# Six products for four outputs in a width-3 convolution inside an eight-core layer kernel

## The chip, the cores and the metric

The kernel runs as one program on all 8 cores of one Trainium2 chip. Each core takes 1,024 of the 8,192 tokens (two sequences of 4,096) and all 4,096 features, and writes its own part of the output; the cores exchange nothing. The metric is the device time of the slowest core in microseconds. The engines are called PE (TensorE, matrix products; PEld is its weight load), DVE (VectorE), ACT (ScalarE), POOL (GpSimd) and SP (SyncE, which issues most DMAs).

## The reference

Cut to what matters (biases, all zero in the inputs, and shapes left out):

```python
xn = layernorm(x)                                  # 4096 features
h = conv1d(xn, conv_w, width=3, 'SAME')            # 4096 -> 3072 = q, k, v of 1024
q, k, v = split(h); qh, kh, vh = q @ wq, k @ wk, v @ wv      # 16 heads of 64
p = softmax(causal(qh * scale @ kh.T))             # in blocks of 128 tokens
s = (p @ vh) @ wo @ proj_w                         # back to 4096
scores = softmax(xn @ router_weight.T)             # 64 experts, top 8
g = silu(xn * sum(top8) + dense(top8) @ expert_bias)
out = x + s * g
```

The convolution is the bulk: 3 x 4096 x 3072 weights of 4 bytes (151 MB) are read by every core.

## The kernel before, in words

The convolution uses a short-filter scheme (Winograd's) that makes two neighbouring outputs from four products instead of six. Tokens are dealt into even and odd ones on the host, 512 columns each. Every 128-feature chunk of the input becomes four planes of 512 columns in bf16 (sums and differences of even and odd columns, in `vreg`), and every filter becomes four planes as well (2 w0, w0+w1+w2, w0-w1+w2, 2 w2).

Stages, in program order:

- Load and layer norm (lines 218 to 285). SP loads eight token tiles; DVE takes statistics (`ln_stats`, L239; `ln_var`, L246), ACT applies them (`ln_apply`). ACT's own queue loads small constants and the router weights `rw` (L223 to 228); `k_c1` is the token that all of these have landed.
- Transform (the loop at L361 over 32 chunks). PE transposes the chunk, ACT copies it out of PSUM, DVE makes three planes, POOL the fourth, PE does the router product of the chunk before and, three chunks behind, the products of convolution pass 0. One filter unit is prepared for every fourth chunk (L401).
- Passes (the loop at L546). 24 convolution passes of 128 output features, each of `UNITS` = 8 units of 4 chunks, with the query projection after pass 8 and the key projection after pass 16 (L288). `conv_unit` (L342) issues 16 matmuls of 512 columns a unit into one of two sets of four PSUM banks. `prep(n)` (L297) loads the unit's 768 KB of filters and makes the planes: one ACT copy of 1,024 columns and three DVE operations of 512. Unit n+2 (`LOOK` = 2) is prepared while PE is at unit n. There are `NF` = 3 load slots and `NU` = 3 plane slots.
- `evac_parts(p)` (L488) turns the four sums of a finished pass into the two outputs: one ACT operation and four DVE operations of 512 columns, kept in the list `drip`; one of them is issued behind each unit's `prep` of the next pass (L563). The result goes to one of nine slots `cvr`.
- The query projection ends with a store of the queries to HBM on SP's queue (L584), which is read back before attention (L598).
- V projection: its weights, `wo`, and `proj_w` are loaded through POOL's queue into the space of `vreg` behind the last units of pass 23 (L591 to 596), then 128 matmuls (L608). Attention over 16 half-blocks (L737) with `wo_group` every fourth. Tail: 32 pieces (L791), each with two products for the expert bias (`kg`), 16 for `proj_w` and two with a row of ones for the projection bias (L807), then DVE, ACT, POOL and a store.

Every engine works through its own queue in program order; a `wait` stands in that queue, so all that was issued behind it on that engine waits as well. All operations are issued by helpers: L201 is a matmul, L205 a transpose, L208 a `tensor_tensor` on DVE or POOL, L212 an `activation`, L70 a DMA.

Of the kernel before, what the change touches and what calls it, by code (L numbers as in the profile page):

```python
# [6 lines left out]
F32 = mybir.dt.float32  # L7
# [9 lines left out]
NF = 3  # L17
NU = 3
LOOK = 2
UNITS = 8  # L20

B_V = 0
B_F = 131072
B_U = B_F + NF * 6144
B_CV = B_U + NU * 4096
CVR = 9
B_KH = B_CV + CVR * 2048
B_TA = B_KH + 16384
# [49 lines left out]
def build_program():  # L78
# [24 lines left out]
    d_ones = din("ones2", [2, 128])  # L103
    d_out = nc.dram_tensor("out", [8, 128, D], F32, kind="ExternalOutput").ap()
    d_qh = nc.dram_tensor("qhs", [128, 8192], BF16, kind="Internal").ap()
    d_pbs = nc.dram_tensor("pbs", [2, 32, 128], BF16, kind="Internal").ap()

    with contextlib.ExitStack() as es:
# [40 lines left out]

        xn = f32v(B_V, 8 * D).rearrange("p (j f) -> p j f", j=8)  # L150
# [13 lines left out]
        esb = [f32v(B_KH + 4160 * i, 516) for i in range(2)]  # L164
        osb = [f32v(B_KH + 4160 * i + 2080, 516) for i in range(2)]
# [20 lines left out]
        ebv = bfv(B_U, D, 64)  # L186
        pbhl = AL[64:66, B_U // 2:B_U // 2 + D]
# [22 lines left out]
        def act(out, in_, func, *toks, bias=0.0, scale=1.0, accum=None, tok=True):  # L210
            if accum is None:
# [56 lines left out]
        k_xen = ln_apply(8, xe, r2, ln_coef(8, r2, k), 1)[0]  # L268
        ed = PS[:, 0:64].rearrange("p (c s) -> p c s", c=NCH)
# [6 lines left out]
        for i in range(8):  # L276
            j = (i % 2) * 4 + i // 2
            ln_stats(j, xn[:, j, :], all_r, k_x[j], 0, 2)
            if i:
                jp = ((i - 1) % 2) * 4 + (i - 1) // 2  # L280
                k_xn[jp] = ln_apply(jp, xn[:, jp, :], all_r, ln_coef(jp, all_r, k_sd), 4)
            k_sd = ln_var(j, all_r, ln_stats(j, xn[:, j, :], all_r, k_x[j], 2, 8))
            if i == 1:
                k_edge = act(t_edge[:], PS[:, 0:64], AF.Identity, k_ed)
# [5 lines left out]
                 [("conv", p) for p in range(17, 24)]  # L290
        stream = [(kind, p, g) for kind, p in passes for g in range(UNITS)]
        f_free = [[k_ed] for _ in range(NF)]
        u_free = [None] * NU
        s_free = [None, None]
        u_ready = [None] * len(stream)

        def prep(n):  # L297
# [29 lines left out]
        p_lg = bank(4)  # L327
# [559 lines left out]
```

How the kernel before makes its waits and increments, by code:

```python
    def wait(self, *toks):  # L48
        for t in toks:
            if t is None:
                continue
            s, v = t
            if self.got.get(s.h.name, 0) >= v:
                continue
            self.got[s.h.name] = v
            self.ops.append(lambda e, s=s, v=v: e.wait_ge(s.h, v))
# [1 line left out]
    def do(self, f, *toks, tok=False):  # L58
        self.wait(*toks)
        if not tok:
            self.ops.append(f)
            return None
        self.sem.n += 1
        self.ops.append(lambda e: f(e).then_inc(self.sem.h, 1))
        return (self.sem, self.sem.n)
# [1 line left out]
    def dma(self, sem, out, in_, *toks):  # L67
        self.wait(*toks)
        sem.n += 16
        self.ops.append(lambda e: e.dma_start(out=out, in_=in_).then_inc(sem.h, 16))
        return (sem, sem.n)
```

## Time and profile before

| what | us |
|---|---|
| median of 3 runs (1243.01 to 1243.75) | 1243.59 |
| span of the profiled execution, slowest core | 1243.0 |
| span of the other cores | 1234.9 to 1242.6 |
| PE busy in that span | 1060.6 |
| DVE / ACT / POOL busy | 723.1 / 428.4 / 166.3 |

PE's busy time counts overlapping, pipelined matmuls, so one matmul's duration is longer than the step from one start to the next; the step is what counts. The same holds in a small way for DVE and ACT, where the next instruction starts some 0.1 us before the row of the one before it ends.

### The profile page before, as it was taken

To read this page: it belongs to the slowest core of one execution; us is meant where nothing else is said; L and a number is where in the kernel's file an instruction comes from. 1 tells how busy PE (TensorE), PEld (TensorE's weight loads), DVE (VectorE), ACT (ScalarE), POOL (GpSimd) and SP (SyncE) were. 2 spreads that over 40 slices of the span, in tenths; PEclk is the share of its full clock that TensorE was granted. 3 is DMA by queue.
4 is the path that set the end of the run, shared out by engine and by line. 5 is a ranking of instruction groups with operands and counts; after the bars stand their busy time and mean duration, and the time that the engine had idled before them with its cause. 6 is when DMAs were issued, how large, how long until landed. Compare 5 with 4: busy or idle time off the path is not lost.

```text
span 1243.0 us, 15637 instructions; the slowest of 8 cores (1234.9 to 1243.0 us)
## 1 busy us (share of the span) xinstructions
PE 1060.6 (85%) x5167; PEld 486.1 (39%) x5196; DVE 723.1 (58%) x1098; ACT 428.4 (34%) x688; POOL 166.3 (13%) x160
## 2 busy tenths in 40 slices
PE   1069989998999979999999999999953565799997
PEld 1034434443444434444444444444421343433332
DVE  7889977775665336666663566666313444354544
ACT  4764333332332323333332433333104454322221
POOL 0057740000000000000000000001200000045444
PEclk9999999998999989999999999999985666699999
DMA  9931128775666387777775667777998000167775
GB/s 288 345 104 51 52 78 255 227 230 175 229 229 204 134 250 248 229 229 228 228 229 165 227 228 229 228 229 218 196 188 144 1 1 1 69 177 226 211 223 180
DMA packets 48008, 229.44 MB, mean 185 GB/s; under 512 B 6356, under 2 KB 6644, under 8 KB 44532
## 3 DMA queue, kind: packets, MB, share of 16 engines
q1 hardware_dynamic: 42872, 213.99, 55.0%
q0 software_dynamic: 3856, 13.27, 6.4%
q10 hardware_dynamic: 1200, 1.16, 0.3%
q8 instruction: 43, 0.70, 0.2%
q14 instruction: 37, 0.30, 0.1%
HBM read 222.79 MB, written 18.89 MB: 194 GB/s over the span
## 4 chain that ended last, share of the span: by engine, by line
PE 76%; DVE 9%; DMA 8%; issue 3%; SPq 2%; ACT 2%; POOLq 0%; DVEq 0%; ACTq 0%
PE PS L201 74%; DVE AL L208 7%; DMA AL<-qhs 4%; DMA AL<-x 3%; PE PS L205 2%; SPq L70 2%; ACT AL L212 1%; DMA AL<-cw 1%; DVE tNm L653 1%; DVE AL L239 0%; ACT AL L214 0%; DVEq L56 0%; POOLq L818 0%; DVE tRr L672 0%; DVE tWmT L473 0%
## 5 line engine op out<-in xcount | busy, mean ns | idle before, releaser
L201 PE MATMUL PS<-AL 128*128 128x512 bf16 (+3 forms) x4586 | 965.9, 380 | 26.7 <-DVE AL L208 17.5
L201 PEld LDWEIGHTS PS<-AL 128*128 128x128 bf16 (+3 forms) x4608 | 427.0, 102 | 550.2 <-issue 99.3
L208 DVE TENSOR_TENSOR AL<-AL 128x512 bf16<-128x512 f32 (+1 forms) x672 | 457.0, 726 | 245.0 <-PE PS L201 205.5
L212 ACT ACTIVATE AL<-AL 128x1024 bf16<-128x1024 f32 x193 | 203.4, 1054 | 429.3 <-PE PS L201 384.2
L208 POOL TENSOR_TENSOR AL<-AL 128x512 bf16<-128x512 f32 (+1 forms) x64 | 117.6, 1838 | 328.9 <-DVE AL L208 275.6
L205 PE MATMUL PS<-tI128f,AL 128*128 128x128 f32 (+2 forms) x300 | 42.6, 283 | 72.5 <-ACT AL L212 66.6
L70 POOL DMA_DIRECT2D AL<-wv x8 | 4.3, 568 | 693.2 <-PE PS L201 693.2
L809 DVE SCALAR_TENSOR_TENSOR AL<-AL,tSc,PS 128x1024 f32<-128x1024 f32 x32 | 40.9, 1280 | 77.2 <-PE PS L201 77.2
L212 ACT ACTIVATE AL<-PS 128x512 f32<-128x512 f32 (+2 forms) x88 | 56.6, 679 | 82.1 <-DVE AL L208 32.3
L208 DVE TENSOR_TENSOR AL<-PS,AL 128x512 f32<-128x512 f32 (+1 forms) x80 | 71.9, 899 | 20.1 <-ACT AL L212 17.9
L212 ACT ACTIVATE AL<-AL,tScb 128x1024 f32<-128x1024 f32 x32 | 36.7, 1147 | 113.1 <-DVE AL L809 113.1
L205 PEld LDWEIGHTS PS<-tI128f,AL 128*128 128x128 f32 (+2 forms) x300 | 36.0, 154 | 84.4 <-issue 79.3
L214 ACT ACTIVATE AL<-PS,tNm 128x128 f32<-128x128 f32 x128 | 44.9, 378 | 58.7 <-DVE tNm L653 58.7
L205 PE MATMUL PS<-tI,AL 128*128 128x128 bf16 x128 | 15.0, 290 | 50.1 <-DVE AL L208 50.1
L239 DVE BATCH_NORM_STATS2 AL<-AL 128x6 f32<-128x512 f32 (+1 forms) x72 | 44.7, 677 | 10.2 <-DMA AL<-x 6.7
L212 ACT ACTIVATE AL<-AL,tNmh,tRh 128x1024 f32<-128x1024 f32 (+1 forms) x33 | 40.9, 1307 | 13.3 <-DVE tNmh L253 13.3
L653 DVE TENSOR_REDUCE tNm<-PS 128x4 f32<-128x512 f32 x32 | 20.6, 686 | 36.1 <-PE PS L201 36.1
L201 PE MATMUL PS<-tMask,tI 128*128 128x512 bf16 x25 | 12.5, 574 | 25.3 <-DMA AL<-qhs 23.9
L208 DVE TENSOR_TENSOR AL<-AL,PS 128x512 f32<-128x512 f32 (+1 forms) x48 | 32.7, 682 | 0.5
L205 PEld LDWEIGHTS PS<-tI,AL 128*128 128x128 bf16 x128 | 11.5, 129 | 53.6 <-issue 53.6
L315 DVE CAST AL<-AL 128x1024 bf16<-128x1024 f32 x16 | 10.9, 692 | 30.4 <-PE PS L201 30.4
L214 ACT ACTIVATION_READ_ACCUMULATOR AL<-PS,tNm 128x1 f32 x128 | 27.9, 218 | 0.0
(51 smaller groups left out, 219.2 us busy)
## 6 DMA issues: line engine op xcount, KB each, us to landing
AL<-cw SPq DMA_DIRECT2D x192, 768.0 KB, 5.2
AL<-x SPq DMA_DIRECT2D x16, 1024.0 KB, 32.7
AL<-x SPq DMA_DIRECT2D x32, 512.0 KB, 4.7
out<-AL SPq DMA_DIRECT2D x32, 512.0 KB, 5.3
AL<-pw POOLq DMA_DIRECT2D x8, 1024.0 KB, 52.3
AL<-wq SPq DMA_DIRECT2D x8, 512.0 KB, 3.8
AL<-wk SPq DMA_DIRECT2D x8, 512.0 KB, 4.0
qhs<-AL SPq DMA_DIRECT2D x1, 2048.0 KB, 9.4
```

The source lines that it names most:

```text
L70: self.ops.append(lambda e: e.dma_start(out=out, in_=in_).then_inc(sem.h, 16))
L201: return PE.do(lambda e: e.matmul(out, lhsT, rhs, start=start, stop=stop, skip_group_check=skip), *toks, tok=tok)
L205: return PE.do(lambda e: e.transpose(out, in_, ident), *toks, tok=tok)
L208: return eng.do(lambda e: e.tensor_tensor(out, a, b, op), *toks, tok=tok)
L212: return AC.do(lambda e: e.activation(out, in_, func, bias=bias, scale=scale), *toks, tok=tok)
L214: return AC.do(lambda e: e.activation(out, in_, func, bias=bias, scale=scale, accum_out=accum), *toks, tok=tok)
L239: k = DV.do(lambda e, c=c: e.bn_stats(stats[rows, s0 + 6 * c:s0 + 6 * c + 6], src[rows, 512 * c:512 * c + 512]), loads[c * len(loads) // 8 ...
L315: k1 = DV.do(lambda e: e.tensor_copy(uq[u], fq[f]), k, u_free[u], tok=True)
L653: a[n]["max"] = DV.do(lambda e, par=par, o=o: e.reduce_max(t_nm[:, o:o + 4], bS[i][par].rearrange("p (q t) -> p q t", q=4), axis=AX.X, neg ...
L809: z_tok[m] = DV.do(lambda e, i=i, t=t, sb0=sb0: e.scalar_tensor_tensor(gw[i], xg[i], t_sc[:, t:t + 1], bank(sb0 + 2, 2), ALU.mult, ALU.add ...
```

## The change

- The convolution makes four outputs from six products (two planes of the filters are scaled copies, four come from a half sum plus or minus a scaled middle tap). Tokens are dealt by four, so a plane has 256 columns: a unit is 24 matmuls of 256 columns. Three PSUM banks form a set; two further banks hold the scaled middle tap.
- `prep` uses ACT (three operations), POOL (one) and DVE (two). `NF` is 4.
- The transform of the input is spread over ACT (five operations a chunk), POOL (two of 512 columns) and DVE (eight of 256).
- `evac_parts` has six parts: three ACT and ten DVE operations, all but one (512 columns) of 256.
- Queries stay on chip; the store and reload are gone. The two PE steps of the router move from passes 2 and 5 into the query and key projections. V's weights come through the filter slots and are cast by DVE and ACT. The projection bias is split into two bf16 rows at the start instead of after the transform. In the tail the row of ones becomes a product over 64 rows, issued in turn with `kg`.

The diff, cut to its core:

```diff
-NF = 3
+NF = 4
 NU = 3
+NE = 3
 ...
         k = ln_var(8, r2, ln_stats(8, xe, r2, [k_xe], 0, 8))
         k_xen = ln_apply(8, xe, r2, ln_coef(8, r2, k), 1)[0]
+        k = act(t_pbh, t_pb, AF.Copy, k_c1)
+        k = tt(DV, t_pbl, t_pb, t_pbh, ALU.subtract, k)
+        GP.dma(S("sPB"), d_pbs[0], t_pbh, k)
 ...
             if kind == "conv":
+                z = 0 if n < 10 else n % 2
                 k = SY.dma(S(f"sF{f}"), fsl[f].rearrange("p t f -> p (t f)"), d_cw[p, g], *f_free[f])
-                k1 = act(us[:, 0::3, :], fsl[f][:, 0::2, :], AF.Copy, k, u_free[u], scale=2.0)
-                st = stm[n % 2]
-                k2 = tt(DV, st, fsl[f][:, 0, :], fsl[f][:, 2, :], ALU.add, k)
-                tt(DV, us[:, 1, :], st, fsl[f][:, 1, :], ALU.add, k2, u_free[u], tok=False)
-                k3 = tt(DV, us[:, 2, :], st, fsl[f][:, 1, :], ALU.subtract)
+                kh_ = act(ev, g20, AF.Copy, k, e_free[e], scale=0.5)
+                kz = act(zb, fsl[f][:, 2, :], AF.Copy, z_free[z], scale=PTA)
+                ke = tt(GP, ev, ev, g02, ALU.add, kh_, k)
+                kc = act(us[:, 4:6, :], g20, AF.Copy, *u_free[u], scale=3.0)
+                tt(DV, us[:, 0:2, :], ev, zz, ALU.add, ke, kz, *u_free[u], tok=False)
+                ku = tt(DV, us[:, 2:4, :], ev, zz, ALU.subtract)
+                f_free[f] = [ke, kc]
+                e_free[e] = ku
+                z_free[z] = ku
 ...
-                for v in (1, 2, 3, 0):
-                    k = mm(h2(bank(setb + v)), usl[u][:, v, cc, :],
-                           vreg[:, 2 * v:2 * v + 2, c, :],
+                for v in range(6):
+                    k = mm(PS[:, 512 * setb + 256 * v:512 * setb + 256 * v + 256], usl[u][:, v, cc, :],
+                           vreg[:, v, c, :], c == 0 and v % 2 == 0, c == NCH - 1,
 ...
+                k_c4 = act(X02, p2, AF.Copy, k_te, *xc_free[i])
+                k_ta = act(tT[:, 0, :], bE[:, 256:512], AF.Copy, k_v[c - 1][1] if c else None, scale=-2.5)
+                k_c5 = act(X13, bO.rearrange("p (a f) -> p a f", a=2), AF.Copy, k_to)
+                k_t0 = act(tT[:, 1, :], bO[:, 0:256], AF.Copy, scale=-2.5)
+                k_ed2 = act(Xed, t_edge[:, 2 * c:2 * c + 2].unsqueeze(2), AF.Copy, k_edge)
+                stt(bM[:, 0:256], bE[:, 0:256], -2.0, X2, k_ta, k_v[c - 1][0] if c else None)
+                k_m4 = stt(bM[:, 256:512], bE[:, 0:256], -0.5, X2, tok=True)
+                stt(m13[:, 0:256], bO[:, 0:256], -2.0, X3, k_t0)
+                k_m = stt(m13[:, 256:512], bO[:, 0:256], -0.5, X3, tok=True)
+                k_g1 = tt(GP, tT, tT, X03, ALU.add, k_t0)
+                k_v0 = tt(GP, vreg[:, 4:6, c, :], tT, Xsh, ALU.add, k_g1, k_ed2)
+                stt(vreg[:, 0, c, :], bM[:, 0:256], PTA, m13[:, 0:256], k_m)
+                stt(vreg[:, 2, c, :], bM[:, 0:256], -PTA, m13[:, 0:256])
+                stt(vreg[:, 1, c, :], bM[:, 256:512], PTB, m13[:, 256:512])
+                k_vd = stt(vreg[:, 3, c, :], bM[:, 256:512], -PTB, m13[:, 256:512], tok=True)
 ...
+            def a0():
+                st["tb"] = act(tb, bank(setb + 1), AF.Copy, kp, st_prev.get("d"), st_prev.get("y1"))
+                st["tc"] = act(tc, P[4], AF.Identity, k_c1, bias=t_cbT[:, p:p + 1])
+            def d0():
+                st["s1"] = tt(DV, P[2], P[0], tb[:, 0:256], ALU.add, st["tb"])
+                st["s2"] = stt(sa, P[1], hb, tb[:, 256:512], ALU.add, ALU.add, k_cbh, st_prev.get("d"))
+            def d1():
+                tt(DV, P[0], P[0], tb[:, 0:256], ALU.subtract, st["s2"], tok=False)
+                st["d2"] = tt(DV, tb[:, 256:512], P[1], tb[:, 256:512], ALU.subtract)
+            def d2():
+                st["w"] = stt(P[3], tb[:, 256:512], 4.0, P[0], ALU.mult, ALU.subtract, st["d2"])
+                st["v1"] = tt(DV, tb[:, 256:512], tb[:, 256:512], P[0], ALU.subtract, st["w"])
+                st["y1"] = act(of4(cvr[i], 1), b8(tb[:, 256:512]), AF.Identity, st["v1"], *cv_free[i],
+                               bias=t_cbT[:, p:p + 1], scale=2.0 * PTA)
+            def d3():
+                st["t"] = stt(tb[:, 0:256], P[2], -2.0, sa, ALU.mult, ALU.add, st["s2"])
+                stt(of4(cvr[i], 2), b8(sa), 2.0, b8(P[2]), ALU.mult, ALU.subtract, *cv_free[i], tok=False)
+            def d4():
+                stt(of4(cvr[i], 0), b8(tb[:, 0:256]), hb, b8(P[5]), ALU.add, ALU.add, st["t"], st["tc"], tok=False)
+                st["d"] = stt(of4(cvr[i], 3), b8(P[3]), PTA, b8(tc), ALU.mult, ALU.add, st["w"])
+            return [a0, d0, d1, d2, d3, d4]
 ...
+                    w0, w1 = router_pe2(bank(setb), bank(setb + 1))
+                    PE.wait(w0, w1)
-                if kind == "q":
-                    k_qsp = SY.dma(S("sQS"), d_qh, kh.rearrange("p c t -> p (c t)"), ke)
 ...
                 kg = mm(bank(sb0 + 2 + h), t_wmT[:, 128 * t:128 * t + 128], ebv[0:64, c0:c0 + 512],
                         True, True, tok=(h == 1))
+                mm(bank(sb0 + h), t_ones[64:128, :], ebv[64:128, c0:c0 + 512], True, False)
```

In `prep`, `g20` and `g02` are the two outer taps in either order, `ev` is a float32 slot of 1,024 columns and `zz` reads the PSUM bank `zb` twice. What a name stands for in `evac_parts`: `P[v]` is the sum of plane v in PSUM.

## Rows read from the trace of the kernel before

**Rows 1.** Six stages: busy us (instructions) of PE, PEld, DVE, ACT, POOL; clock, DMA share, GB/s.

```profile
0.00:72.26 72.26, 6.42 (x40) 4.93 (x40) 53.76 (x106) 46.17 (x47) 2.25 (x9) 1.00 0.85 284
72.26:176.43 104.17, 95.24 (x505) 46.23 (x506) 100.92 (x123) 42.70 (x74) 75.83 (x94) 1.00 0.17 54
176.43:888.60 712.17, 696.67 (x3207) 315.32 (x3215) 421.96 (x697) 227.42 (x239) 12.73 (x24) 0.99 0.71 220
888.60:942.64 54.04, 27.55 (x125) 12.21 (x127) 8.20 (x12) 5.46 (x9) 0.54 (x1) 0.81 1.03 185
942.64:1081.46 138.82, 81.45 (x665) 53.27 (x673) 60.88 (x96) 68.66 (x288) 0.00 (x0) 0.63 0.15 35
1081.46:1243.00 161.54, 153.31 (x627) 54.16 (x640) 77.38 (x64) 38.00 (x33) 74.93 (x32) 0.99 0.65 196
```

**Rows 2.** Groups by shape, 480 to 580 us: count, busy us and mean ns, idle before.

```profile
L201 PE MATMUL PS<-AL 128*128 128x512 bf16 x465 | 100.5, 380 | 0.0
...
L208 DVE TENSOR_TENSOR AL<-AL 128x512 bf16<-128x512 f32 x58 | 37.5, 688 | 35.6 <-PE PS L201 35.6
```

**Rows 3.** Three short stretches, columns as in Rows 1.

```profile
1076.19:1079.71 3.52, 3.52 (x35) 2.85 (x33) 0.97 (x2) 0.94 (x3) 0.00 (x0) 1.00 0.66 268
...
295.58:301.00 5.42, 5.42 (x13) 1.87 (x14) 2.21 (x4) 0.00 (x0) 0.00 (x0) 0.50 0.37 117
...
943.00:945.00 2.00, 2.00 (x12) 0.48 (x10) 0.69 (x2) 0.00 (x0) 0.00 (x0) 0.50 0.97 180
```

**Rows 4.** Timeline of ACT and DVE, load and layer norm: start, us.

```profile
6.31 0.65 ACTq L70 DMA_DIRECT2D AL<-rw  x1
...
58.59 1.25 DVE L239 BATCH_NORM_STATS2 AL<-AL 128x6 f32<-128x512 f32 x2
...
64.10 0.37 DVE L246 BATCH_NORM_AGGREGATE tMv<-AL 128x2 f32<-128x48 f32 x1
...
70.37 1.98 ACT L212 ACTIVATE AL<-AL 128x1024 bf16<-128x1024 f32 x2
```

**Rows 5.** Groups by shape, whole span.

```profile
L208 POOL TENSOR_TENSOR AL<-AL 128x1024 f32<-128x1024 f32 x32 | 74.9, 2342 | 275.6 <-DVE AL L208 275.6
...
L208 DVE TENSOR_TENSOR AL<-PS,AL 128x1024 f32<-128x1024 f32 x32 | 39.0, 1218 | 1.8 <-PE PS L201 1.8
...
L212 ACT ACTIVATE AL<-PS 128x512 f32<-128x512 f32 x64 | 35.0, 596 | 55.5 <-DVE AL L208 32.3 <-PE PS L205 17.2 <-PE PS L201 4.1
...
L733 DVE TENSOR_SCALAR AL<-PS,tBoT 128x256 bf16<-128x256 f32 x16 | 7.7, 484 | 33.2 <-PE PS L201 33.2
```

**Rows 6.** Timeline around two stalls of PE; in brackets, idle before and releaser.

```profile
295.58 1.01 PE L201 MATMUL PS<-AL 128*128 128x512 bf16 x2 [4.42 <-DVE tWmT L473]
...
450.32 1.29 DVE L208 TENSOR_TENSOR AL<-AL 128x512 bf16<-128x512 f32 x2 [0.17 <-DVE AL L208]
...
451.76 0.59 PE L201 MATMUL PS<-AL 128*128 128x512 bf16 x1 [8.28 <-DVE AL L208]
```

**Rows 7.** Groups by shape, 80 to 170 us (transform).

```profile
L208 DVE TENSOR_TENSOR AL<-AL 128x512 bf16<-128x512 f32 x100 | 80.2, 873 | 1.9 <-DVE AL L208 0.9 <-ACT AL L212 0.7 <-PE PS L201 0.2
L208 POOL TENSOR_TENSOR AL<-AL 128x512 bf16<-128x512 f32 x29 | 38.6, 1331 | 5.3 <-POOL AL L377 1.5 <-ACT AL L212 1.0
```

**Rows 8.** DMA issues: count, KB each, us from issue to landing.

```profile
AL<-rw ACTq DMA_DIRECT2D x1, 1024.0 KB, 29.4
```

**Rows 9.** Timeline of PE at the start of attention and in the tail.

```profile
943.59 0.61 PE L201 MATMUL PS<-AL 64*128 64x128 bf16 x8
...
1086.29 0.60 PE L201 MATMUL PS<-AL,tWmT 64*128 64x512 bf16 x2
1086.82 1.90 PE L201 MATMUL PS<-AL 128*128 128x512 bf16 x8
1088.65 0.38 PE L201 MATMUL PS<-AL,tOnes 2*128 2x512 bf16 x1
...
1088.97 0.60 PE L201 MATMUL PS<-AL 128*128 128x512 bf16 x2
```

More of the change, by code:

```diff
@@ L248, in ln_var @@
             return act(t_sd[rows, j:j + 1], t_mv[rows, 2 * j + 1:2 * j + 2], AF.Sqrt, k, k_eps,
-                       bias=t_eps[rows, :], scale=4.0)
+                       bias=t_eps[rows, :], scale=9.0)
         def ln_coef(j, rows, k):
@@ new lines, in build_program, with two @@
+                X1, X3 = xc[i][:, 513:769], xc[i][:, 770:1026]
+                def two(first, step):
+                    return xc[i][:, first:first + 2 * step].rearrange("p (a f) -> p a f", a=2)[:, :, 0:256]
+                X02, X13 = two(0, 257), xc[i][:, 512:1026].rearrange("p (a f) -> p a f", a=2)[:, :, 1:257]
+                X03 = bass.AP(X0.tensor, X0.offset, [X0.ap[0], [770, 2], [1, 256]])
+                Xsh = bass.AP(X0.tensor, X0.offset + 1, [X0.ap[0], [768, 2], [1, 256]])
+                Xed = bass.AP(X0.tensor, X0.offset + 256, [X0.ap[0], [513, 2], [1, 1]])
@@ L505, in e4, with stt @@
-            def e4():
-                st["d"] = tt(DV, eo(cvr[i], 1), b8(ta), b8(bank(setb + 3)), ALU.subtract, st["d1"])
+            P = [PS[:, 512 * setb + 256 * v:512 * setb + 256 * v + 256] for v in range(6)]
+            hb = t_cbh[:, p:p + 1]
+            def stt(out, a, s, b, o0, o1, *toks, tok=True):
+                return DV.do(lambda e: e.scalar_tensor_tensor(out, a, s, b, o0, o1), *toks, tok=tok)
+            def a0():
+                st["tb"] = act(tb, bank(setb + 1), AF.Copy, kp, st_prev.get("d"), st_prev.get("y1"))
+                st["tc"] = act(tc, P[4], AF.Identity, k_c1, bias=t_cbT[:, p:p + 1])
@@ new lines, in proj_unit @@
+            dst, bias, sc = (qh, t_bqT, 0.125) if kind == "q" else (kh, t_bkT, 1.0)
+            for h in range(2):
+                b = pj["at"] % 3
+                pj["at"] += 1
+                PE.wait(*pj["free"][b])
+                for kc in range(8):
+                    k = mm(bank(setb + b), uq[u][:, 128 * kc:128 * kc + 128],
+                           cvr[(cv0 + kc) % CVR][:, 512 * h:512 * h + 512],
+                           kc == 0, kc == 7, *cv_tok[cv0 + kc], tok=(kc == 7))
+                ke = act(dst[:, g, 512 * h:512 * h + 512], bank(setb + b), AF.Identity, k, k_bq,
+                         bias=bias[:, g:g + 1], scale=sc)
+                pj["free"][b] = [ke]
@@ L534, in proj_unit @@
+            u_free[u] = [k]
+            if g == UNITS - 1:
+                for kc in range(8):
+                    cv_free[(cv0 + kc) % CVR] = [k]
             return ke
@@ L566, in build_program @@
                         k_unit23.append(k_pass[p])
+                        if g >= 5:
+                            for x in range(3):
+                                prep(len(stream) - 8 + 3 * (g - 5) + x)
                     n_done += 1
@@ L788, in build_program @@
             load(m)
-        PE.wait(last["exp"], a[NHB - 2]["exp"], last["pts"], last["o"], *k_ao[3], k_eb, k_pb)
+        PE.wait(last["exp"], a[NHB - 2]["exp"], last["pts"], last["o"], *k_ao[3], k_eb)
         DV.wait(last["s"], rd["sc"])
@@ L883 @@
         y = np.asarray(r["out"]).reshape(1024, D)
-        out[c, 0::2] = y[:512]
-        out[c, 1::2] = y[512:]
+        for q in range(4):
+            out[c, q::4] = y[256 * q:256 * q + 256]
     return out.reshape(2, 4096, D)
```

344 lines of the change are left out of this document (158 added, 186 removed).

## The prediction

> **What bounds the kernel now.** I read the table of busy time by stage first [rows 1]. From 176.4 to 888.6 us PE is busy 98% of the time at full clock, DVE 59% and ACT 32%: these 712 us are bound by PE, and the change aims at them. Next the groups in a quiet stretch there [rows 2]: 465 products in 100 us, a step of 0.2158 us each, so a unit of 16 takes 3.45 us and a pass 27.6. Before that lie two stages where PE does not count: the load with the layer norm (72 us), and the transform (104 us) with DVE busy 97% of it. V's projection (54 us) has PE busy half the time, attention (139 us) runs at a mean clock of 0.63, and the tail (162 us) has PE busy 95%. PE at its new work is only the floor of a pass; the other engines' queues have to be walked through as well.
>
> **PE's new floor.** A product of 256 columns with its own weight load is in the trace: from 1076.19 to 1079.71, cut at two copies that follow 4 x 8 such products, 32 of them (35 with those that overlap the edges) take 3.52 us at clock 1.00, 0.110 each [rows 3]. So a unit of 24 takes 2.63 us and a pass 21.
>
> **Prices.** An ACT copy of 1,024 columns ends 1.05 us after its start and lets the next start after 0.95 (two in 1.98 [rows 4]); of 512, 0.6 and 0.5 [rows 5]; of 256 I take 0.4 and 0.3. A DVE operation of 1,024 columns with one operand in PSUM takes 1.22, two in a row 2.36, less 0.08 where a third follows [rows 5, 6]. One of 256 takes 0.48 [rows 5] and lets the next start after 0.39; one that needs its predecessor's result starts 0.17 after its end [rows 6]. POOL takes 2.34 for 1,024 columns [rows 5] and 1.25 for 512 (between half of that and the 1.33 with DVE at work [rows 7]). A handoff between engines is 0.15 (DVE's pair ends at 451.61, PE starts at 451.76 [rows 6]).
>
> **The load.** The bias split now stands on ACT and DVE ahead of the eight tiles' statistics and waits for `k_c1`. `rw` is issued at 6.31 and lands 29.4 later [rows 4, 8]: 35.7, and DVE resumes at 36.4. A tile takes it 5.88 (58.59 to 64.47 [rows 4]), the first 0.4 less: eight end at 83.0 instead of 64.5. What hid behind the arrival of x is exposed: **+18.5**. ACT's layer norm then ends at 88.9, not 70.4.
>
> **The transform.** Two units are prepared first, both through one PSUM bank (`z` is 0 for n < 10), so unit 1's middle tap waits for unit 0's DVE pair: ACT 1.05, handoff, POOL 2.34, handoff, DVE 2.36, then 0.5 + 0.95 on ACT before the first chunk's copies. The first `t0` starts 9.0 after the layer norm, at 97.9. From there each chunk turns in one loop, because `tT` exists once: POOL's second operation ends, then 0.15, ACT 0.3 (`ta`), 0.5 (`c5`), 0.4 (`t0`), 0.15, POOL 1.25, 0.15, 1.25, in all 4.15. DVE's eight operations (3.1 + 0.26 for one dependence) fit in it. Behind every fourth chunk, though, `prep` puts its pair on DVE ahead of the next chunk: it starts when POOL, 3.2 after `t0`, has spent 2.34 more, and ends at 8.05. Then four short operations, PE's transposes and `c5` bring the second `t0` at 10.95 instead of 8.3. Four chunks take 19.25. Three chunks at 4.15, seven groups of 19.25 and 8.9 at the end (the last pair, then `k_lgfree`) are 156, so pass 1 starts at 254.0 instead of 176.4: **+77.6** with the load. Lower bound: DVE's work alone, 32 x 4.1, would give +53. PE then works 2.6 of 4.8 us per chunk; if that costs it the clock, up to +15: I take **+4**.
>
> **A pass.** DVE has 8 pairs of 2.28 and ten operations of 0.39, with 0.35 for dependences: 22.5. ACT's `y1` stands in its queue ahead of the next unit's `ev`, and waits for `v1`, which stands on DVE behind unit 5's pair. So once a pass ACT is brought back to where DVE is. Counted from the start of `y1`: `ev` of unit 6 ends at 1.36, POOL at 3.85, DVE can start at 4.0. It stood idle since `v1` ended at -0.15. Then, unit by unit: pair 6 ends at 6.4, pair 7 (behind `d3`) at 9.4, pair 8 (behind `d4`) at 12.5, pair 9 at 14.8. The next pass's unit 2 ends at 17.0. Its unit 3 is late again: ACT's middle tap of unit 2 waits for pair 8 (12.63), after it come `kc`, `tb`, `tc` and the next `ev`, then POOL, and DVE starts at 18.6. Pairs 3, 4 and 5 with `d0` and `d1` end at 20.9, 24.0 and 27.1, and the next `y1` starts at 28.2. That is 22.5 of work, 4.1 and 1.6 of waiting: **28.2**, against 27.6 before. PE waits 4.9 us for unit 6. A wait of 4.42 us cost it the clock: 0.50 from the restart to 301.0 [rows 3, 6], 2.7 us of work lost. PE would end units 6 and 7 some 2.4 us later, and `kc` and `tb` wait for those: I worked through the same list with it and got 29.7. I take 29.0 (ends 27.0, where DVE's second wait is hidden, and 30.5).
> Passes 9 and 17 follow a projection and have no evacuation beside them: 21 for PE and 2.3 at the start, since ACT begins unit 2 only behind the last copies of the projection. The projections stay at 27.6. In the key projection PE waits for two router copies on DVE that stand behind the whole evacuation, 5.5 + 1.4, and its clock: 9.5. Passes 1, 10 and 18 gain 3 each, as their first units lie ready. Sum: 21 x 29.0 + 2 x 23.3 + 2 x 27.6 + 9.5 - 9 = 711 against 712.2: **-1** (-43 to +31). The stalls that go are inside the 712: the reads behind the store of queries (8.3 [rows 6]) and the router's (4.4).
>
> **A rule against the trace.** With POOL at work DVE's operations of 512 columns take 873 ns, without it 688, and POOL's 1331 [rows 2, 7]. All these had two operands in SBUF; the new pairs have one there and one in PSUM, so I charge nothing. The Trainium skill says so too ("SBUF — State Buffer", Who interferes with whom): a VectorE instruction with at most one SBUF input, outside its two-port modes, does not contend with GpSimd. No row here shows a PSUM operand beside a working POOL, and the slower prices are a rival below.
>
> **V and attention.** Nothing waits for the queries any more. But ten loads of V's weights (two are prepared twice) go through four slots, each freed by its cast, and share the DMA engines with `wo` and `proj_w`; the last evacuation stands behind the casts. The last cast falls some 17 us after pass 23, the evacuation 5.5 later; 128 products take 27.6 and the clock 2.5: 49 to 53 in place of 54.0 [rows 1]. Without the sharing of the DMA engines it would be 45. **-5** (-9.5 to 0). Attention is unchanged.
>
> **The tail.** A piece is 2 x 1.83 for 16 products, 0.53 for the two `kg`, 2 x 0.32 for the rows of ones [rows 9]: 4.83. Now 16 x 0.2158 + 0.1, and four products on half the rows each. Eight such of 128 columns on alternating halves took at most 0.61 at clock 0.50, where one after the other would be 0.85 [rows 3, 9], so they overlap: about 0.55, piece 4.1, **-22** over 32. One after the other it is -10; POOL's 2.34 and DVE's 2.5 per piece hide either way.
>
> **The sum.** 1243.0 + 77.6 + 4 - 1 - 5 - 22 = 1296.6, and the median lies 0.6 above the span: 1297.
>
> **Rivals.**
> - PE is the bound of a pass after all. It needs DVE to be ahead at unit 5, so that `y1` stops ACT for little. For it: pass 10 starts so, and PE then waits only some 2 us, a pass of 23.1. Against: 22.5 us of DVE's work plus any gap already exceeds 21, and the list above forgets a lead within one pass. It would be 21 x 5.9 = 124 less: 1173. Between the two, if the transform runs at DVE's price and a pass at 26, lies 1297 - 25 - 63 = 1209. Together 0.17; this is the other side. It decides from a pass of 26.4, where the total meets 1243.
> - POOL and DVE do get in each other's way: pairs longer by 873/688, POOL by 14%. A pass is then 8 x 0.64 + 0.4 longer, 34, the total about 1410. 0.06.
> - PE loses its clock in the transform too and recovers late in each pass: +11 and 21 x 1.5, 1340. 0.10.
> - The change does what it says, as products, columns and banks match; the code leaves no doubt in this.
>
> **How the numbers follow.** The forecast has 0.65 and a range of its own of 1255 to 1335, from the pass's ends (-42, +31), partly offset by the tail's and V's. The range of 1250 to 1345 takes in the clock and leaves out the fast rival and the contention. A measurement here can tell about 0.2% (2.5 us). Faster: 0.17; within: 0.02; slower: 0.81.
>
> **What would show it.** Right: the first statistics of a tile start near 36 us, pass 1 near 254, four chunks take some 19 us; in a pass ACT waits for DVE longest at `y1`, PE for DVE once for over 4 us with the clock at 0.50 after it, and the tail's piece is 4.1. Wrong: DVE idle less than 3 us per pass, a pass under 26.4, or the constants landing early.

## The result, and the profile after

| | before | after |
|---|---|---|
| median of the runs (lowest to highest), us | 1243.6 (1243.0 to 1243.8) | 1333.5 (1331.4 to 1337.0) |
| span of the profiled execution, us | 1243.0 | 1332.1 |
| ratio of the times, 95% interval | | 1.072 (1.070 to 1.074) |

The change makes the kernel 7.2% slower: 1333.5 us against the 1297 predicted, inside the range of 1250 to 1345. Of the runs reported further down, one of e3 (1363.4 us) and one of e4_hold (1337.8 us) lay over 1.5% above the fastest run of the same kernel, with several cores at a lower clock, and are left out of the times given.

Where it went is read from the same table by stage as before, with the stages cut at the same events (end of the layer norm, first product of pass 1, last product of pass 23, first products of attention and of the tail; columns as in [rows 1]):

```profile
0.00:87.97 87.97, 6.65 (x40) 4.90 (x40) 48.84 (x101) 44.45 (x46) 2.47 (x8) 1.00 0.75 241
87.97:257.75 169.78, 109.60 (x568) 59.52 (x569) 115.32 (x279) 82.06 (x194) 100.78 (x75) 0.86 0.14 46
257.75:985.74 727.99, 600.79 (x4684) 474.31 (x4684) 522.62 (x657) 503.17 (x648) 435.29 (x196) 0.91 0.65 209
985.74:1052.86 67.12, 31.02 (x130) 13.07 (x129) 11.42 (x21) 10.36 (x15) 18.90 (x31) 0.72 0.92 169
1052.86:1190.78 137.92, 80.82 (x673) 52.50 (x674) 60.76 (x96) 68.88 (x288) 0.00 (x0) 0.68 0.16 36
1190.78:1332.10 141.32, 131.37 (x640) 51.18 (x640) 77.35 (x64) 38.12 (x33) 75.07 (x32) 0.98 0.77 223
```

Against [rows 1] pass 1 starts 81.3 us later, the passes take 15.8 more, V 13.1 more, attention 0.9 less and the tail 20.2 less: 89.1 in all. The largest part thus lies ahead of the passes; but the passes, which the change was meant to shorten, did not become shorter either. In them PE is busy 83% in place of 98%, at a mean clock of 0.91, and DVE, ACT and POOL stand at 72, 69 and 60%: **no engine is full**. The chain of waits tells the same; PE's share fell from 76% to 32% (the kernel before, then after):

```profile
PE 76%; DVE 9%; DMA 8%; issue 3%; SPq 2%; ACT 2%; POOLq 0%; DVEq 0%; ACTq 0%
...
PE 32%; DVE 22%; issue 15%; POOL 12%; ACT 10%; DMA 6%; ACTq 1%; DVEq 1%; POOLq 0%; SPq 0%
```

What a unit costs is in the groups by shape from 300 to 490 us, some six and a half passes:

```profile
L209 PE MATMUL PS<-AL 128*128 128x256 bf16 x1234 | 152.2, 287 | 38.2 <-DVE AL L216 37.2
...
L216 DVE TENSOR_TENSOR AL<-AL,PS 128x1024 bf16<-128x1024 f32 x103 | 120.3, 1212 | 46.8 <-POOL AL L216 46.8
L216 POOL TENSOR_TENSOR AL<-AL 128x1024 f32<-128x1024 f32 x50 | 118.0, 2360 | 67.5 <-ACT AL L220 66.0 <-ACT PS L220 0.4
...
L220 ACT ACTIVATE AL<-AL,tCbT 128x256 bf16<-128x256 f32 x7 | 3.6, 508 | 36.4 <-DVE AL L216 36.4
```

The last row is `y1`: half a microsecond of work, 5.2 us of standing still each time. One turn of the ring, in the timeline:

```profile
561.04 0.51 ACT L220 ACTIVATE AL<-AL,tCbT 128x256 bf16<-128x256 f32 x1 [5.20 <-DVE AL L216]
...
562.70 7.19 POOL L216 TENSOR_TENSOR AL<-AL 128x1024 f32<-128x1024 f32 x3 [6.32 <-ACT AL L220]
...
565.29 2.35 DVE L216 TENSOR_TENSOR AL<-AL,PS 128x1024 bf16<-128x1024 f32 x2 [4.34 <-POOL AL L216]
...
567.78 15.95 PE L209 MATMUL PS<-AL 128*128 128x256 bf16 x120 [4.77 <-DVE AL L216]
...
578.26 2.35 DVE L216 TENSOR_TENSOR AL<-AL,PS 128x1024 bf16<-128x1024 f32 x2 [2.46 <-POOL AL L216]
...
581.65 2.35 DVE L216 TENSOR_TENSOR AL<-AL,PS 128x1024 bf16<-128x1024 f32 x2 [1.03 <-POOL AL L216]
```

ACT waits for DVE at `y1`; POOL waits for ACT, since unit 6's `ev` stands behind `y1`; DVE then waits for POOL, and PE for DVE. The next `y1` starts at 590.86, 29.8 later. DVE's three waits there are 7.8, so its own work is 22.0. The passes 2 to 7 take 29.1 on average (from `tc` to `tc`).

### The profile page after: what moved, and what is told of

It reads as the page before. It is cut to its first block, busy times and chain, and to the rows that moved or that the text cites. A ratio compares the mean times of both kernels' runs of the same rounds, so it can differ in the third digit from the quotient of the medians.

```text
span 1332.1 us, 20313 instructions; the slowest of 8 cores (1323.0 to 1332.1 us)
## 1 busy us (share of the span) xinstructions
PE 960.3 (72%) x6732; PEld 655.5 (49%) x6732; DVE 836.3 (63%) x1217; ACT 747.0 (56%) x1221; POOL 632.5 (47%) x341
## 4 chain that ended last, share of the span: by engine, by line
PE 32%; DVE 22%; issue 15%; POOL 12%; ACT 10%; DMA 6%; ACTq 1%; DVEq 1%; POOLq 0%; SPq 0%
PE PS L209 30%; DVE AL L216 14%; POOL AL L216 12%; ACT AL L220 9%; PE PS L213 3%; DVE AL L247 3%; DMA AL<-wv 2%; DMA AL<-rw 2%; DMA out<-AL 1%; DVE AL L531 1%; DVE AL L705 1%; DVE PS L216 1%; DVE PS L531 1%; DVEq L61 1%; DMA AL<-cw 1%
## 5 line engine op out<-in xcount | busy, mean ns | idle before, releaser
L209 PE MATMUL PS<-AL 128*128 128x256 bf16 (+4 forms) x6144 | 872.3, 312 | 172.7 <-DVE AL L216 121.7
L216 POOL TENSOR_TENSOR AL<-AL 128x1024 f32<-128x1024 f32 (+2 forms) x288 | 603.0, 2097 | 625.7 <-ACT AL L220 395.7
L209 PEld LDWEIGHTS PS<-AL 128*128 128x128 bf16 (+3 forms) x6144 | 597.4, 105 | 445.8 <-issue 267.0
L216 DVE TENSOR_TENSOR AL<-AL,PS 128x1024 bf16<-128x1024 f32 (+1 forms) x408 | 458.9, 1166 | 206.5 <-POOL AL L216 178.3
L220 ACT ACTIVATE AL<-AL 128x1024 bf16<-128x1024 f32 (+3 forms) x423 | 401.2, 982 | 91.4 <-DMA AL<-wv 37.4
L220 ACT ACTIVATE AL<-PS 128x512 f32<-128x512 f32 (+4 forms) x177 | 90.0, 557 | 123.2 <-PE PS L213 71.3
L220 ACT ACTIVATE PS<-AL 128x512 f32<-128x512 f32 x192 | 114.0, 594 | 32.6 <-DVE AL L216 31.5
L414 DVE SCALAR_TENSOR_TENSOR AL<-PS,AL 128x256 bf16<-128x256 f32 (+1 forms) x192 | 69.4, 417 | 3.3
L222 ACT ACTIVATE AL<-PS,AL 128x128 f32<-128x128 f32 x128 | 44.9, 379 | 34.1 <-DVE AL L705 31.2
L216 DVE TENSOR_TENSOR AL<-PS,AL 128x1024 f32<-128x1024 f32 (+1 forms) x56 | 48.8, 871 | 1.1 <-PE PS L209 1.1
```

What stands on the lines that cost most here:

```text
L209: return PE.do(lambda e: e.matmul(out, lhsT, rhs, start=start, stop=stop, skip_group_check=skip), *toks, tok=tok)
L216: return eng.do(lambda e: e.tensor_tensor(out, a, b, op), *toks, tok=tok)
L220: return AC.do(lambda e: e.activation(out, in_, func, bias=bias, scale=scale), *toks, tok=tok)
L222: return AC.do(lambda e: e.activation(out, in_, func, bias=bias, scale=scale, accum_out=accum), *toks, tok=tok)
L414: return DV.do(lambda e: e.scalar_tensor_tensor(out, a, s, b, ALU.mult, ALU.add), *toks, tok=tok)
```

## Experiments on the pass

The theory: a pass is DVE's 22 us of work plus what DVE waits for POOL, and most of that wait is made by where `y1` stands in ACT's queue. The rivals: POOL's or DVE's own throughput, and the clock.

**e1: `y1` two units later.**

```diff
             def d2():
-                st["y1"] = act(of4(cvr[i], 1), b8(tb[:, 256:512]), ...
             def d4():
+                st["y1"] = act(of4(cvr[i], 1), b8(tb[:, 256:512]), ...
```

> ACT's operation y1 of the evacuation is moved two units later in ACT's queue, behind the ev, zb and kc of the units 6 and 7; nothing else changes. Theory 1 (the long wait of a pass is made by y1's place: ACT stands 4.85 us there, so unit 6 is late for POOL, DVE and PE): ACT's wait before y1 (116.5 us in 24 passes) nearly goes, the PE stall of 4.8 us per pass too, the clock in the passes stays at 1.00, a pass falls from 29.2 to 23.5 to 25.5, and the kernel takes 1333.5 - 21 x (3.7 to 5.7) = 1214 to 1256. Rival A (DVE's own work with its dependences and handoffs, or the chain ACT, POOL, DVE per unit, fills a pass whatever y1 does): the wait reappears at tb or at another unit, a pass stays over 28, the kernel over 1305. Rival B (the clock, once lost, is the larger part and PE loses it at any stall): the long stall goes, half-clock stretches stay, a pass 26.5 to 28, the kernel 1275 to 1305.

Measured 1219.8 us (1216.6 to 1230.2), 0.982 of the kernel before (0.975 to 0.989). A pass takes 23.59. One `y1` in the timeline, and the waits of DVE, PE and ACT in about three and a half passes, from 560 to 642 us (us in all, how often, longest):

```profile
585.17 0.49 ACT L220 ACTIVATE AL<-AL,tCbT 128x256 bf16<-128x256 f32 x1
...
ACT PS L220 <- DVE AL L216: 8.8, 22, 0.5
DVE AL L216 <- POOL AL L216: 5.0, 6, 1.5
PE PS L209 <- DVE AL L216: 4.9, 14, 0.6
```

PE's longest wait is 0.6 in place of 4.8, `y1` starts without any wait, and the granted clock from 300 to 500 us is 1.00, its higher level, in place of 0.91. Against the kernel before, the gain of 1.8% is small but clear of the noise. Theory 1 holds: one instruction of half a microsecond, moved in its queue, is worth 114 us.

**e9: one unit later only.** The same lines go to `d3`.

> As e1, but y1 is moved by one unit only: behind the ev, zb and kc of unit 6 and ahead of those of unit 7. Theory 1 (what counts is how much of ACT's work on later units stands behind y1 while it waits for DVE): 2.5 us of unit 6's work fill the wait, some 2.3 of it are left, unit 7 then comes about 1 us late on DVE; a pass takes 23.6 to 24.8, the kernel 1220 to 1246. Rival (any stop of ACT inside a pass costs the full turn through ACT, POOL and DVE, over 4 us): a pass over 27, the kernel over 1295.

Measured 1251.2 us in its one run, a pass 25.1. The wait at `y1` and what is late next, in the timeline:

```profile
576.12 0.51 ACT L220 ACTIVATE AL<-AL,tCbT 128x256 bf16<-128x256 f32 x1 [2.21 <-DVE AL L216]
...
580.38 2.35 DVE L216 TENSOR_TENSOR AL<-AL,PS 128x1024 bf16<-128x1024 f32 x2 [1.42 <-POOL AL L216]
...
582.88 2.78 PE L209 MATMUL PS<-AL 128*128 128x256 bf16 x24 [1.66 <-DVE AL L216]
```

The 2.2 left at `y1` make unit 7 late by 1.4 (2.3 and 1 were expected). The pass came out 0.3 longer than expected, far from the rival's 27: what ACT's queue holds behind the wait sets the price. The kernel took 5 us more than expected. Part of that is the clock's: cores 0 to 3 were granted 0.81 for some 160 us, and the slowest of them ended at 1249.3 us, while cores 4 to 7 ended at 1243.7 to 1245.0.

**e6: half of POOL's columns, `y1` left in its place.**

```diff
-                ke = tt(GP, ev, ev, g02, ALU.add, kh_, k)
+                ke = tt(GP, ev[:, :, 0:256], ev[:, :, 0:256], g02[:, :, 0:256], ALU.add, kh_, k)
```

> POOL's addition of a unit is done on half of its columns only (the other half of the even filter planes keeps the halved tap without the sum, so the output changes), which takes about 1.25 in place of 2.36 us, eight times a pass. Theory 1 (POOL counts only in the two places of a pass where DVE is brought to wait for it, unit 6 and the next pass's unit 3): a pass shortens by 1.1 to 2.3, the conv stage by 25 to 50, and the transform by 8 x 1.1 = 9: the kernel takes 1275 to 1300. Rival (POOL's throughput or its handoffs on every unit bound the pass): a pass shortens by 8 x 1.1 = 9 down to DVE's own 22.5, that is by 6.5, the kernel takes 1180 to 1200. Second rival (DVE's work alone bounds): a pass stays within 0.5 of 29.2, the kernel above 1310.

Measured 1263.3 us in its one run, below the range given, and a pass of 26.5 on average. POOL's operation takes 1.27, and DVE's waits in a turn:

```profile
564.52 2.35 DVE L216 TENSOR_TENSOR AL<-AL,PS 128x1024 bf16<-128x1024 f32 x2 [0.23 <-ACT AL L220]
...
568.00 2.35 DVE L216 TENSOR_TENSOR AL<-AL,PS 128x1024 bf16<-128x1024 f32 x2 [1.12 <-POOL AL L216]
...
580.38 2.35 DVE L216 TENSOR_TENSOR AL<-AL,PS 128x1024 bf16<-128x1024 f32 x2 [3.26 <-POOL AL L216]
```

The wait behind `y1` is shorter by just POOL's 1.08 (4.34 to 3.26), and the two further waits by 2.14 together (3.49 to 1.35), where I had counted one of at most 1.6. The rival's 22.5 is far off; the ring stands though POOL is idle most of the time.

**e7: both, `y1` late and half of POOL's columns.**

> e1 with POOL's addition on half of its columns (as e6; the output changes). With y1 late a pass took 23.59. Theory 1 (what is left of a pass is DVE's own 22.5, with about 1 us of waiting for POOL at the next pass's unit 3): a pass takes 22.4 to 23.2, the conv stage 10 to 25 us less than in e1, the transform some 10 less, the kernel 1185 to 1207. Rival A (POOL still sets the pass through the wait of each unit): a pass falls to PE's 21 or near it, under 22, the kernel under 1175. Rival B (POOL is hidden altogether): the pass stays within 0.2 of 23.59, the kernel 1206 or more.

Measured 1180.3 us in its one run, 5 below the range. A pass takes 22.48, as expected; the transform also lost 10. With the waits gone DVE's own work binds. The same subtraction gives the same work in every kernel:

| | pass, us | DVE's waits in it | difference |
|---|---|---|---|
| after | 29.8 | 4.34 + 2.46 + 1.03 | 22.0 |
| e6 | 26.5 | 3.26 + 1.12 + 0.23 | 21.9 |
| e9 | 25.1 | 1.42 + 1.48 + 0.18 | 22.0 |
| e1 | 23.59 | 1.48 + 0.19 | 21.9 |
| e7 | 22.48 | 0.6 (3.6 in 6.2 passes) | 21.9 |

## Experiments on the stages beside it

**e2: the bias rows first.** Their load is issued ahead of all constants, with its own token:

```diff
+        k_pb = AC.dma(S("sC0b"), t_pb, d_pb)
...
-        AC.dma(S("sC1"), t_pb, d_pb)
...
-        k = act(t_pbh, t_pb, AF.Copy, k_c1)
+        k = act(t_pbh, t_pb, AF.Copy, k_pb)
```

> The bias rows that are split into two halves are loaded first on ACT's queue with a semaphore of their own, so that the split no longer waits for all constants, rw among them. Theory 1 (that wait moves DVE's statistics and with them all that follows by 18.5 us): the first statistics of a tile start 14 us or more ahead of the 37.14 of after, the layer norm ends near 70, the kernel takes 1313 to 1318. Rival (the statistics are bound by the arrival of x as in the kernel before, or the clock's later losses take the gain back): the layer norm ends later than 80 or the kernel takes 1325 or more.

The kernel took 1327.7 us (1320.9 to 1334.9), not the 1313 to 1318, and the stretch itself did as expected: that is the second half of what I had named as the rival, a gain in the stretch that the clock takes back later. First the kernel after, then e2, DVE's split and first statistics and the last layer norm:

```profile
36.52 0.31 ACT L220 ACTIVATE AL<-AL 32x128 bf16<-32x128 f32 x1 [20.67 <-DMA AL<-rw]
36.93 0.28 DVE L216 TENSOR_TENSOR AL<-AL 32x128 bf16<-32x128 f32 x1 [24.97 <-ACT AL L220]
37.14 1.27 DVE L247 BATCH_NORM_STATS2 AL<-AL 128x6 f32<-128x512 f32 x2
...
83.34 4.63 ACT L220 ACTIVATE AL<-AL,tNmh,tRh 128x1024 f32<-128x1024 f32 x4 [0.68 <-DVE tNmh L261]
```

```profile
15.83 0.28 DVE L216 TENSOR_TENSOR AL<-AL 32x128 bf16<-32x128 f32 x1 [4.20 <-ACT AL L220]
16.04 4.83 DVE L247 BATCH_NORM_STATS2 AL<-AL 128x6 f32<-128x512 f32 x8
...
65.39 4.63 ACT L220 ACTIVATE AL<-AL,tNmh,tRh 128x1024 f32<-128x1024 f32 x4 [0.68 <-DVE tNmh L261]
```

The layer norm ends 18.0 us earlier and pass 0's `tc` comes at 240.1 in place of 259.0, 18.9 earlier. What was lost again is the clock: this execution was granted 0.81 for long stretches, between the two levels. The stretch of the query projection with pass 9, and then five passes, of after and of e2:

```profile
492.66:547.59 54.93, 50.80 (x337) 32.45 (x336) 39.65 (x78) 40.70 (x55) 25.83 (x11) 1.00 0.69 218
...
319.25:465.03 145.78, 118.19 (x962) 97.44 (x961) 109.44 (x130) 105.74 (x137) 94.39 (x41) 0.91 0.68 219
```

```profile
475.48:537.83 62.35, 60.66 (x334) 35.77 (x333) 40.66 (x78) 40.95 (x56) 25.95 (x11) 0.81 0.58 191
...
299.65:446.23 146.58, 129.77 (x965) 105.10 (x963) 109.49 (x131) 105.96 (x136) 93.86 (x40) 0.81 0.68 217
```

The projections, where PE is the bound, are 7.4 and 8.4 longer, the rest behind pass 22 4.5. The five passes are within 0.8: the length of the ring hardly changes with PE's clock, which speaks against the clock as its cause a second time. In the same execution cores 0 and 1, on the same die as the core shown, were granted 1.00 in the query projection, took 54.2 there, and ended at 1313.5 and 1313.1 us, where theory 1 had the kernel. The Trainium skill ("TensorE: Matmul & The Clock Gate", Part 1) describes a third state of 13/16 of the clock, for a whole die under dense work on several of its cores. The 0.81 shown here agrees with its size; the 1.00 of cores 0 and 1 of that die, and of after through the same projection, does not agree with the rest, and the measurement decides.

**e3: DVE's pair one chunk later in the transform.** `prep` hands back its pair, and the loop issues it behind the next chunk's eight operations:

```diff
+                def pair():
+                    tt(DV, us[:, 0:2, :], ev, zz, ALU.add, ke, kz, *u_was, tok=False)
+                    ku = tt(DV, us[:, 2:4, :], ev, zz, ALU.subtract)
...
                 k_v[c] = (k_vd, k_v0)
+                while late:
+                    late.pop(0)()
```

> In the transform alone, DVE's pair of a prepared unit is issued one chunk later, behind the eight short operations of the next chunk, so that these no longer wait for POOL's addition of the unit. Theory 1 (four chunks take 20.2 us because the pair stands ahead of the next chunk on DVE and waits there for POOL): four chunks take 17 to 18, pass 1 starts 15 to 22 us earlier than the 257.75 of after, the kernel takes 1311 to 1318. Rival (the transform is bound by DVE's work of 4.1 us per chunk plus pairs, or POOL's additions in its loop take the same time at another place): less than 6 us, 1327 or more.

Four chunks, from one of POOL's additions to the next, take 16.7 in place of 20.2, and pass 0's `tc` comes 23.9 earlier; 1.3 of that lie in the load, so the transform gave 22.6, just over the 15 to 22 expected. In the kernel after, DVE and PE stand still at such a place for 3.3 and 5.5; in e3 (last line) the pair follows without a wait:

```profile
134.60 2.35 DVE L216 TENSOR_TENSOR AL<-AL,PS 128x1024 bf16<-128x1024 f32 x2 [3.33 <-POOL AL L216]
...
137.77 1.94 PE L213 MATMUL PS<-tI128f,AL 128*128 128x128 f32 x8 [5.48 <-DVE PS L414]
...
131.13 2.34 DVE L216 TENSOR_TENSOR AL<-AL,PS 128x1024 bf16<-128x1024 f32 x2
```

The time is 1318.8 us (1312.1 to 1322.5), 0.8 over the range expected: in the profiled execution the key projection with pass 17 took 69.4 at a clock of 0.78, 9.5 more than in after, where it was 0.94.

**e4_hold: `wo` and `proj_w` wait for the casts of V's weights.**

```diff
-            k_wo = GP.dma(S("sWO"), wob[kc], ..., k_unit23[2])
+            k_wo = GP.dma(S("sWO"), wob[kc], ..., k_unit23[2], *k_wvb)
```

> The loads of wo and proj_w on POOL's queue, which started in pass 23, wait for the casts of V's weights. Theory 1 (V's weights take 9.4 us each because these 40 loads share the DMA engines with them): a load of V's weights takes 4.5 to 6 us, as one of the query weights did, the last cast ends 10 to 16 us earlier, the kernel takes 1317 to 1325. Rival A (what binds is that ten loads go through four slots one after the other, with two prepared twice): the loads get faster but the stage shortens by under 5 us, 1329 or more. Rival B (wo or proj_w now lands too late for attention or the tail): a wait for them appears there, and the time does not fall or rises.

**e4_both: also no second preparation of V's weights 0 and 1.**

```diff
-                    prep(n_done + LOOK)
+                    if p < 23 or g < 6:
+                        prep(n_done + LOOK)
```

> As e4_hold, and V's weights 0 and 1 are no longer prepared a second time: eight loads in place of ten. With the loads of wo and proj_w held, the last cast in e4_hold fell at 1014.0, some 18 us after the last product of pass 23, and its loads took 5.2 us each. Theory 1 (both the shared DMA engines and the two extra loads in four slots delay V's start): V starts a further 4 to 8 us earlier than in e4_hold, that is 15 to 19 us after pass 23's last product in place of the 38 us of after, and the kernel takes 1333.5 - (19 to 23) = 1310 to 1315. Rival (only the sharing counts): V's start as in e4_hold, 23 us after pass 23, the kernel 1317 or more.

The first row is of after's page (DMA issues, time to landing last), then its timeline where V starts:

```profile
AL<-wv SPq DMA_DIRECT2D x10, 512.0 KB, 9.4
AL<-wq SPq DMA_DIRECT2D x8, 512.0 KB, 4.5
...
1018.03 1.06 ACT L220 ACTIVATE AL<-AL 128x1024 bf16<-128x1024 f32 x1 [2.75 <-DMA AL<-wv]
...
1024.04 2.29 PE L209 MATMUL PS<-AL 128*128 128x512 bf16 x5 [1.67 <-DVE AL L531]
```

From pass 23's last product to the point from which V's products run on (behind the last evacuation): 38.3 us in after, 22.7 in e4_hold (a load takes 5.2), 10.0 in e4_both (4.7), where 15 to 19 were expected. So both parts count, the sharing 15.6 and, with it gone, the two extra loads 12.7, more than I gave them; the extra loads were not taken out alone. My "these 40 loads" was wrong: only 16 of them (8 of `wo`, 8 of `proj_w`, issued from 977.5 to 985.8) run beside V's loads in after. The other 24 are issued from 1025.2 on, behind the casts. V's three loads ahead of the 16 took 4.2 to 5.2 us, the seven beside them 7.9 to 13.0. In e4_hold, then e4_both:

```profile
1018.96 11.38 PE L209 MATMUL PS<-AL 128*128 128x512 bf16 x52 [1.67 <-DVE AL L531]
...
997.31 1.06 ACT L220 ACTIVATE AL<-AL 128x1024 bf16<-128x1024 f32 x1 [1.47 <-DMA AL<-wv]
...
1003.32 8.91 PE L209 MATMUL PS<-AL 128*128 128x512 bf16 x31 [1.67 <-DVE AL L531]
```

The times: 1325.3 us for e4_hold (1317.4 to 1329.6), 0.3 over the range expected (its key projection also took 69.4 in the profiled execution, at 0.78), and 1313.8 for e4_both (1308.6 to 1315.7), inside the range though V's start lay outside its own.

**e5: e1, e2, e3 and e4_both together.**

> y1 two units later, the bias rows first, DVE's pair one chunk later in the transform, V's weights loaded once and ahead of wo and proj_w: the edits of e1, e2, e3 and e4_both together. Theory 1 (four separate waits on separate stretches, so that the gains add up): 1219.8 - 18.5 - 20 - 20 = 1161, between 1150 and 1178, so faster than both kernels. Rival (the stretches are coupled through the clock or the DMA engines and part of the gains is given back): over 1185.

Measured 1158.6 us (1156.2 to 1162.7), 0.931 of the kernel before (0.927 to 0.934). The gains of the stretches add up, as the sum written before the run has them. The kernel times of e2, e3 and e4_both alone would have given 1180, since those executions lost part of their gain to the lower clock.

**e8: and the router's copies ahead of the evacuation.** In front of the key projection:

```diff
             else:
-                while drip:
-                    drip.pop(0)()
                 PE.wait(*set_free[si])
+                if kind == "k":
+                    w0, w1 = router_pe2(bank(setb), bank(setb + 1))
+                while drip:
+                    drip.pop(0)()
```

> e5_all, and in front of the key projection the router's transposes and its two copies on DVE are issued ahead of the evacuation of pass 16 instead of behind it. Theory 1 (the key projection starts 6 to 7 us late because the two copies stand behind ten operations of the evacuation, and the clock is lost with it): PE's wait there falls from 5.9 us to under 2.5, the time from pass 16's tc to pass 17's falls from 60.0 to 52 to 55, and the kernel takes 5 to 8 us less than e5_all, some 1154. Rival (the first units of keys, whose weights DVE casts behind the evacuation, bind anyway): a gain under 2 us.

Measured 1150.1 us (1144.4 to 1155.2), 0.924 of before (0.917 to 0.931): **faster than both kernels**. PE's wait at the copies is 1.10 in place of 5.49, and that stretch takes 54.1 against e1's 60.0 (e5's 67.5 ran at a clock of 0.80). On the cores granted 1.00 there it took 59.9 to 61.0 in e5 and 54.1 to 55.0 in e8: the stretch is 6 shorter. What the kernel gains by it is less sure. The intervals of e5 and e8 overlap, the 8.5 us between them mix the edit with the clock, and cores 0, 1, 6 and 7, at full clock there in both profiled executions, ended only 2.6 to 6.3 us earlier. PE at the copies in e5 and in e8, then two stretches of e8, four and five passes:

```profile
630.51 1.86 PE L209 MATMUL PS<-AL 128*128 128x512 bf16 x4 [5.49 <-DVE tWmT L521]
635.05 15.27 PE L209 MATMUL PS<-AL 128*128 128x512 bf16 x70 [1.10 <-DVE tWmT L521]
...
268.76:369.58 100.82, 100.82 (x770) 83.53 (x768) 87.95 (x104) 84.74 (x109) 75.63 (x32) 0.81 0.78 249
493.77:611.62 117.85, 109.77 (x962) 91.69 (x961) 109.03 (x131) 106.08 (x137) 95.00 (x41) 1.00 0.85 268
```

At 0.81 a pass takes 25.2 with PE busy all the time: there PE is the bound. At 1.00 it takes 23.57 with DVE busy 93%.

## Why the prediction was right, and where it was short

- **Load, +18.5.** The first statistics start at 37.1 (36.4 predicted), the layer norm ends at 88.0 (88.9); e2 takes 18.0 back. Right, cause included.
- **Transform.** Pass 1 starts at 257.75; 254.0 and 4 for the clock were predicted. The pair that waits for POOL was the cause (e3). Four chunks took 20.2 for 19.25, and the clock is part of that: after the stop shown at e3, PE's eight transposes took 1.94 where they took 1.31 later, and its ten products 3.37 for 1.84 (clock 0.50 from 137.8 to 142.8 us, 1.00 from 145.7 to 148.8).
- **A pass, 29.0.** Measured 29.1 in passes 2 to 7, `y1` the cause (e1). DVE's first wait was 4.3 (4.1 predicted), its work 22.0 for 22.5, its second wait 3.5 for 1.6. This second wait is longer because ACT waits for PE there (1.9 and 0.3 us), as in the second of the two lists, that of 29.7, which had PE late from its clock. So the mechanism is as predicted, but 29.0 was the middle of two lists of which neither is exact, and that the number was met so closely is partly luck.
- **Passes 1, 10 and 18 "gain 3 each".** They gained nothing (31.6, 29.8 and 29.1): a lead of two units is lost inside the pass, as the list itself said. That is 9 of the 16.8 us by which the passes missed their -1. Some 3.5 more are what these three were longer than 29.0 (the other 18 average 29.0), and 4 are pass 9's stretch, next.
- **Projections and pass 9.** The key projection with pass 17 came as predicted (59.8 for 60.4). The query projection with pass 9 took 54.9 for 50.9: PE waited 1.9 for the router's first two copies on DVE, and 1.6 and 0.4 at pass 9's first units, where the router's last step stands ahead of DVE's pair. I had written that this pass has no evacuation beside it, and forgot the router's steps in the same list.
- **V, -5.** This failed, by 18.1 us. The step "the last cast falls some 17 us after pass 23" had seen all the causes, the ten loads, the four slots and the shared DMA engines, but sized them too small: the last cast started 32 us after it, since a load took 9.4 us, twice that of a query weight. Without the sharing I had said V would take 45 in place of 49 to 53, a price of 4 to 8; e4_hold shows 15.6. The two extra loads, which had no price of their own, were worth 12.7 more (e4_both).
- **Tail, -22.** Measured -20.2 on the slowest core, and -22 on cores 2 and 4 (139.3). The slowest core's DVE waits there for stores of the output to land (11.2 us in five waits), which the sum left out. The piece is 4.09 (4.1 predicted); each `kg` and its product of the row of ones start within 0.02 us, so they do overlap:

```profile
1194.88 0.39 PE L209 MATMUL PS<-AL,tWmT 64*128 64x512 bf16 x1
1194.88 0.39 PE L209 MATMUL PS<-AL,tOnes 64*128 64x512 bf16 x1
...
1195.41 3.63 PE L209 MATMUL PS<-AL 128*128 128x512 bf16 x16
```

- **The rule on contention.** DVE's pairs took 1.21 each beside a POOL that was busy 60% of the time, and POOL's operation 2.36, against 1.22 and 2.34 in [rows 5]. Over the whole span of after, the 189 of these DVE operations that lay wholly beside a working POOL took 1.21 on average, and the 95 that ran with POOL idle 1.21 as well. So the Trainium skill's rule ("SBUF — State Buffer", Who interferes with whom) is borne out for one operand in PSUM, and the rival at 1410 falls.
- **Rivals.** "PE is the bound after all" fell by the pass, 29.1 against the 26.4 named; it comes true only in e8, with the queues rearranged, and there only at a clock of 0.81. "The clock" named 1340, which lies nearer to 1333.5 than 1297 does, but its parts did not come: pass 1 started at 257.75, within the 254 and 4 predicted, not 11 later, and a pass took 29.1, not 30.5. The clock is low (0.91) as an effect: with the ring gone it is 1.00, and the ring stays as long at 0.81.

So the sum, 1296.6, was 35.5 us short of the profiled 1332.1: V 18.1, the passes 16.8, the tail 1.8, less 0.9 in attention and 0.3 before pass 1. The direction and its causes were right, but the size was not met well: the kernel is 90 us slower where 53 were forecast, 1333.5 lies just inside the narrower range (1255 to 1335), and V left its own range (-9.5 to 0).

## What to carry to other kernels

When work is spread over more engines, walk each queue: an instruction that waits for a later engine holds up all that stands behind it, and if the later engine needs just that, the two turn in a ring in which nobody is busy. Such a ring shows as the same gap once per period and as a tiny instruction with a large idle time before it; the cure that paid most here was to issue that instruction later (e1, 114 us). A shorter operation on POOL, one engine of the ring, also gained (e6, 70 us in its one run), but left the ring standing. The Trainium skill ("Perfetto Trace Analysis", Optimization Strategy) reads such repeating gaps as a possible want of buffers; here e1 removed them with the buffers unchanged, so the queue's order is to be looked at first.

## What was not expected of the hardware

- The granted clock has a third value here, 0.81, for 100 to 160 us at a time, in some executions and not in others (on no core of the profiled ones of before and after), and on two or four cores of a die: on cores 2 and 3 from 228 to 389 us and 4 and 5 from 639 to 801 in e5, on 0 to 3 in e9. It costs only where PE is the bound: the projections (62.4 for 54.9 with the pass behind) and, once the ring is gone, the passes (25.2 for 23.6).
- Sixteen loads on POOL's queue nearly doubled the time of SP's loads beside them: 9.4 us (median) with them, 5.2 in e4_hold without.
